# Two mixture rows per token: stored apart and added after loading, or added by the scatter itself

**Profile.** One profiled execution on the slowest core, in us unless ns is written; L12 is line 12 of the kernel. 1 busy time (PEld: TensorE's weight loads), 2 busy tenths in 40 slices (PEclk: granted clock), 3 DMA queues, 4 the chain that ended last, 5 costly groups with the idle time before them and its releaser, 6 DMA issues. The chain is left out here.

```text
span 1086.1 us, 18063 instructions
## 1 busy us (share of the span) xinstructions
PE 964.3 (89%) x5606; PEld 631.9 (58%) x5608; DVE 854.7 (79%) x1910; ACT 619.4 (57%) x1248; POOL 568.8 (52%) x631
## 2 busy tenths in 40 slices
PE   5679999999999999999999946899997999999950
PEld 4443344343434434378888835655656888888850
DVE  7568999999999999145555548799993999999975
ACT  6117888888888888733333316233334667766642
POOL 7220588644434430025555546388781677767770
PEclk9999999999999999999999975699997999999985
DMA  6835757454453541236666643034313576667719
GB/s 208 308 104 175 210 160 210 141 156 149 161 169 114 183 125 38 88 114 207 198 189 198 198 114 89 25 115 129 92 40 100 192 218 201 217 210 215 223 55 237
DMA packets 121521, 170.37 MB, mean 157 GB/s; under 512 B 18801, under 2 KB 80594, under 8 KB 118354
## 3 DMA queue, kind: packets, MB, share of 16 engines
q1 hardware_dynamic: 94290, 110.94, 34.8%
q0 software_dynamic: 18688, 54.08, 14.6%
q10 hardware_dynamic: 8448, 4.20, 1.6%
HBM read 106.71 MB, written 63.76 MB: 157 GB/s over the span
## 5 line engine op out<-in xcount | busy, mean ns | idle before, releaser
L1667 DVE TENSOR_REDUCE nmax<-ps 128x1 f32<-128x512 f32 x512 | 324.2, 681 | 40.0 <-PE ps L1028 38.4
L1297 ACT ACTIVATE stage<-ps 128x512 f32<-128x512 f32 x512 | 274.4, 594 | 60.7 <-PE ps L1022 54.7
L841 POOL DMA_INDIRECT token_y<-stage,ids_now x184 | 181.1, 984 | 132.7 <-DVE stage L1723 59.4
L1028 PE MATMUL ps<-stage,stage 32*128 32x512 f32 x512 | 183.9, 505 | 15.6 <-DVE nmax L1667 11.1
L797 POOL DMA_INDIRECT slots_x<-xn,pos x128 | 154.4, 1206 | 40.7 <-issue 39.6
L1022 PE MATMUL ps<-stage,stage 32*128 32x512 f32 x512 | 167.1, 480 | 8.6 <-ACT stage L1297 6.9
L1168 PEld LDWEIGHTS ps<-stage,stage 128*128 128x128 f32 (+1 forms) x1288 | 165.0, 191 | 13.7 <-DVE stage L1791 2.1
L1168 PE MATMUL ps<-stage,stage 128*128 128x128 f32 (+1 forms) x1288 | 171.2, 276 | 1.5 <-DVE stage L1791 1.5
L1022 PEld LDWEIGHTS ps<-stage,stage 32*128 32x128 f32 x512 | 68.3, 181 | 148.6 <-ACT stage L1297 131.5
L324 PE MATMUL ps<-stage,stage 128*128 128x512 f32 x322 | 141.1, 438 | 3.6 <-issue 3.6
L1123 PE MATMUL ps<-stage,stage 128*32 128x512 f32 x1024 | 136.4, 605 | 0.0
(11 more groups left out here) (225 smaller groups left out, 1538.1 us busy)
## 6 DMA issues: line engine op xcount, KB each, us to landing
stage<-halves_w SPq DMA_DIRECT2D x23, 1024.0 KB, 5.2
stage<-halves_w SPq DMA_DIRECT2D x23, 704.0 KB, 4.6
stage<-slots_x SPq DMA_DIRECT2D x46, 260.0 KB, 2.9
stage<-q_halves SPq DMA_DIRECT2D x32, 256.0 KB
halves_w<-stage POOLq DMA_DIRECT2D x16, 512.0 KB
k_halves<-stage SPq DMA_DIRECT2D x24, 256.0 KB
q_halves<-stage SPq DMA_DIRECT2D x24, 256.0 KB
stage<-k_halves SPq DMA_DIRECT2D x128, 48.0 KB
```

What stands on the lines that cost most here:

```text
L841: pool.indirect_dma_start(out=token_y, out_offset=bass.IndirectOffsetOnAxis(ap=ids_now[:, r, q:q + 1], axis=0), in_=ysb[:, r, q, :], in_of ...
L1028: pe.matmul(ps[:, (0, 1, 7)[bank_of(i)], :], head_rows(Qs, g2, j2)[:, t * P:(t + 1) * P], head_rows(Ks, g2, j2), start=True, stop=True).th ...
L1297: act.activation(probs[:, t % 2, j, :], ps[:, 2 + bank_of(i), :], ACT.Exp, scale=SCALE).then_inc(exp_set, 1)
L1667: dve.tensor_reduce(nmax[:, g % 2, at:at + 1], ps[:, (0, 1, 7)[bank_of(i)], :], AX, ALU.max, negate=True).then_inc(max_set, 1)
```

**Timings so far.**

| what | value |
|---|---|
| median of 3 runs | 1092.17 us (1085.03 to 1101.16) |
| profiled execution, its own time | 1087.96 us |
| its span | 1086.1 us |
| busy share | PE 89%, DVE 79%, ACT 57%, POOL 52% |
| scatters of results (L841) | 184, of 984 ns mean, first at 477.2 us, last at 1059.7 us |
| loads of results | 16 + 16, at 642.2 to 1072.6 us |
| DMA in slices 1 to 4 of 40 (27 us each) | 208, 308, 104, 175 GB/s |
| DMA by the software queue | 54.08 MB, 14.6% of 16 engines |

**Reference program.**

```python
# block 0
xn = _layernorm(x)
s  = attention(xn)                                   # softmax attention, 16 heads
y  = top-2 experts of xn: (gelu(xt @ w1[e]) * (xt @ v1[e])) @ w2[e]
g  = _silu(sum_k weight_k * y_k + bias)              # two rows per token, summed
x  = x + s * g
# block 1: linear attention; experts with biases and a layer norm of their own
g  = _silu(einsum('te,eth->th', c, y))               # two rows per token, summed, no bias
x  = x + s * g
```

**Change tried.**

`token_y` becomes one tensor per block with one row per token. A DMA at the start writes the bias (block 0) or zero (block 1) to all 4096 rows of each, 2 x 2 MB, from one SBUF row per partition, in SyncE's queue after the first store of the halves and before the first load of them. The scatter adds onto the rows. A token's two choices lie in different tiles, so the scatter of tile i now also waits until all four DMAs of tile i-1 have landed. The combination loads one row per token (eight loads of 256 KB), and VectorE's addition is gone; the silu reads the loaded rows. Block 0's weighting is one VectorE operation per tile in place of four. The row numbers are written to `xn` once and not per choice and block.

```diff
+        def begin_sums(eng):
+            for L, row in enumerate((fbias_bc, zero_row)):
+                eng.dma_start(token_y[L][TOKEN_ROW:TOKEN_ROW + TOKENS, :].rearrange("(p a) d -> p a d", p=P),
+                              spread(row[:, :], 1, [P, TOKENS // P, D])).then_inc(ld_b, 16)
...
             sp.wait_ge(ks_const, GROUPS)
+            begin_sums(sp)
             steps(sp, attend)
...
                     if 0 in part:
                         pool.wait_ge(ids_now_set[L], i + 1)
+                        if i >= 1:
+                            pool.wait_ge(y_stored[L][1 - r], 64 * ((i + r) // 2))
...
                         pool.indirect_dma_start(
-                            out=token_y, out_offset=bass.IndirectOffsetOnAxis(ap=ids_now[:, r, q:q + 1], axis=0),
-                            in_=ysb[:, r, q, :], in_offset=None).then_inc(y_stored[L][r], 16)
+                            out=token_y[L], out_offset=bass.IndirectOffsetOnAxis(ap=ids_now[:, r, q:q + 1], axis=0),
+                            in_=ysb[:, r, q, :], in_offset=None, compute_op=ALU.add).then_inc(y_stored[L][r], 16)
...
             norm_and_scatter(0)
+            pool.wait_ge(ld_b, 16 * (N_B + 2))
             experts(0)
...
-                for b in range(SEQS):
-                    if b >= 4:
-                        sp.wait_ge(z_ready[L], b - 3)
-                    load_output(sp, b, 0)
+                for b in range(0, SEQS, 2):
+                    load_output(sp, L, b)
...
-                act.wait_ge(z_ready[L], b + 1)
-                if b + 4 < SEQS:
-                    load_output(act, b + 4, 1)
+                act.wait_ge(gathered[b], 16 * (L + 1))
...
-                act.activation(sg[:, r, :, :], zg[:, r, :, :], ACT.Silu).then_inc(silu_set[L], 1)
+                act.activation(sg[:, r, :, :], yg[:, b, :, :], ACT.Silu).then_inc(silu_set[L], 1)
...
-                    for q in range(4):
-                        ins = dve.scalar_tensor_tensor(ysb[:, r, q, :], ps[:, 5 + r, q * P:(q + 1) * P],
-                                                       wrow[:, r, q:q + 1], fbias_bc[:, :], ALU.mult, ALU.add)
-                    ins.then_inc(y_read[L], 1)
+                    K = 4
+                    dve.tensor_tensor(ysb[:, r, 0:K, :], ps[:, 5 + r, 0:K * P].rearrange("p (q d) -> p q d", q=K),
+                                      spread(wrow[:, r, 0:K], 2, [P, K, D]), ALU.mult).then_inc(y_read[L], 1)
...
-                def weigh(b):
-                    r = b % 2
-                    dve.wait_ge(gathered[b % 4], 64 * L + 32 * (b // 4 + 1))
-                    if b >= 2:
-                        dve.wait_ge(silu_set[L], b - 1)
-                    dve.tensor_tensor(zg[:, r, :, :], yg[:, b % 4, 0, :, :], yg[:, b % 4, 1, :, :], ALU.add
-                                      ).then_inc(z_ready[L], 1)
```

More of the change, by code:

```diff
@@ L59, in build @@
     TOKENS, TOKEN_ROW = SEQS * SEQ, TILES * TILE
-    token_y = nc.dram_tensor("token_y", [TOKEN_ROW + 2 * TOKENS, D], F32, kind="Internal").ap()
+    token_y = [nc.dram_tensor(f"token_y{L}", [TOKEN_ROW + TOKENS, D], F32, kind="Internal").ap() for L in range(2)]
     halves_w = [nc.dram_tensor(f"halves_w{L}", [EXPERTS, P, 2, 2 * (F0, F1)[L]], F32, kind="Internal").ap()
@@ L105, in build @@
         fbias_bc = sb("fbias_bc", [P, D])
+        zero_row = sb("zero_row", [P, D])
         br_bc = sb("br_bc", [P, EXPERTS])
@@ L243, in build @@
         take(LOADS_AT)
-        yg = take(4, 2, QT, D)
-        zg = take(2, QT, D)
+        yg = take(SEQS, QT, D)
         sg = take(2, QT, D)
@@ L262, in build @@
         logit_mm, z_set, e_set = two("logit_mm"), two("z_set"), two("e_set")
-        hot_set, tot_mm, carry_set = two("hot_set"), two("tot_mm"), two("carry_set")
-        pos_mm, pos_set, scattered = two("pos_mm"), two("pos_set"), two("scattered")
+        hot_set, tot_mm, carry_set = two("hot_set"), sem("tot_mm"), two("carry_set")
+        pos_mm, pos_set, scattered = sem("pos_mm"), two("pos_set"), two("scattered")
         row_set, ids_set, ids_now_set = sem("row_set"), two("ids_set"), two("ids_now_set")
@@ L282, in build @@
         y_stored = [[sem(f"y_stored{L}{r}") for r in range(2)] for L in range(2)]
-        gathered = [sem(f"gathered{n}") for n in range(4)]
-        z_ready, silu_set, x_set = two("z_ready"), two("silu_set"), two("x_set")
+        gathered = [sem(f"gathered{n}") for n in range(SEQS)]
+        silu_set, x_set = two("silu_set"), two("x_set")
         rows_weighted, gated_set = sem("rows_weighted"), sem("gated_set")
@@ L358, in chunk_steps, with load_output @@
                 step(m, m, 0, lambda n, m=m: 0 <= m + n < TOK_TILES)
[L360 to L364, removed]
+        def load_output(eng, L, b):
+            at = TOKEN_ROW + b * SEQ
+            eng.dma_start(yg[:, b, :, :], token_y[L][at:at + SEQ, :].rearrange("(t p) d -> p t d", p=P)
+                          ).then_inc(gathered[b], 16)
+        def begin_sums(eng):
+            for L, row in enumerate((fbias_bc, zero_row)):
+                eng.dma_start(token_y[L][TOKEN_ROW:TOKEN_ROW + TOKENS, :].rearrange("(p a) d -> p a d", p=P),
+                              spread(row[:, :], 1, [P, TOKENS // P, D])).then_inc(ld_b, 16)
         def turned_bank(L, b):
@@ L640, in _ @@
             fill(kmask[:, :], 1.0)
+            pool.memset(zero_row[:, :], 0.0)
             pool.wait_ge(pool_con, 10)
@@ L789, in norm_and_scatter @@
                     pool.wait_ge(xn_set[L], SEQS)
-                    pool.iota(xn[:, :, D:D + 1], [[P, TOK_TILES], [0, 1]], base=TOKEN_ROW + n * TOKENS, channel_multiplier=1,
-                              allow_small_or_imprecise_dtypes=True).then_inc(row_set, 1)
+                    if L == 0 and n == 0:
+                        pool.iota(xn[:, :, D:D + 1], [[P, TOK_TILES], [0, 1]], base=TOKEN_ROW, channel_multiplier=1,
+                                  allow_small_or_imprecise_dtypes=True).then_inc(row_set, 1)
                     pool.wait_ge(pos_set[L], 1)
                     pool.tensor_copy(xn[:, :, D + 1:DX], wsel[:, :, n:n + 1]).then_inc(row_set, 1)
-                    pool.wait_ge(row_set, 4 * L + 2 * n + 2)
+                    pool.wait_ge(row_set, 2 * L + n + 2)
                     for t in range(TOK_TILES):
@@ L986, in totals @@
                                    start=True, stop=True)
-                mm.then_inc(tot_mm[L], 1)
+                mm.then_inc(tot_mm, 1)
             def positions(L, bank, col, pbank):
@@ L997, in positions @@
                 pe.matmul(ps[:, pbank, :], ones64[:, :], carry[:, :, :].rearrange("p c e -> p (c e)"),
-                          start=False, stop=True).then_inc(pos_mm[L], 1)
+                          start=False, stop=True).then_inc(pos_mm, 1)
             def attend(u, g, b, now):
@@ L1299, in attend @@
                         if isinstance(u, int) and u == -1 and (t, j) == (0, 3):
-                            act.wait_ge(tot_mm[0], 1)
+                            act.wait_ge(tot_mm, 1)
                             act.activation(tot[:, :], ps[0:CHOICES, 2, 0:EXPERTS], copy_f).then_inc(carry_set[0], 1)
                         if isinstance(u, int) and u == -1 and (t, j) == (1, 3):
-                            act.wait_ge(pos_mm[0], 1)
+                            act.wait_ge(pos_mm, 1)
                             act.activation(off[:, :], ps[:, 3, 0:EXPERTS], copy_f)
@@ L1422, in first_outputs @@
                     act.wait_ge(y_stored[L][r], 64 * ((TILES + 1 - r) // 2))
-                for b in range(4):
-                    load_output(act, b, 1)
+                for b in range(1, SEQS, 2):
+                    load_output(act, L, b)
             def gate(L, b):
                 r = b % 2
-                act.wait_ge(z_ready[L], b + 1)
-                if b + 4 < SEQS:
-                    load_output(act, b + 4, 1)
+                act.wait_ge(gathered[b], 16 * (L + 1))
                 if b >= 2:
                     act.wait_ge(x_set[L], b - 1)
-                act.activation(sg[:, r, :, :], zg[:, r, :, :], ACT.Silu).then_inc(silu_set[L], 1)
+                act.activation(sg[:, r, :, :], yg[:, b, :, :], ACT.Silu).then_inc(silu_set[L], 1)
             for b in range(SEQS + 1):
@@ L1629, in routing @@
                 choices(L)
-                dve.wait_ge(tot_mm[L], 1)
+                dve.wait_ge(tot_mm, L + 1)
                 link(dve.tensor_copy(tot[:, :], ps[0:CHOICES, 6, 0:EXPERTS]))
@@ L1636, in routing @@
                 chunk_head(chunk, 0, 1)
-                dve.wait_ge(pos_mm[L], 1)
+                dve.wait_ge(pos_mm, L + 1)
                 link(dve.tensor_copy(off[:, :], ps[:, 6, EXPERTS:2 * EXPERTS]))
@@ L1646, in routing @@
                 if L == 1:
-                    dve.wait_ge(z_ready[0], SEQS)
+                    dve.wait_ge(silu_set[0], SEQS)
                 dve.tensor_copy(pos[:, :], posf[:, :]).then_inc(pos_set[L], 1)
@@ L1877, in combine @@
                 if L == 1:
```

(9 more changed lines are left out.)

**After the run.** The edit cost 13.5% of the run time.

The changed kernel takes 1233.36 us (median of 10 runs, 1229.85 to 1254.16) against 1088.74 us before (10 runs): ratio 1.1345, 95% interval 1.1303 to 1.1386. It is 145 us slower, and above the range of the forecast.

What follows compares the result with a forecast made beforehand. The prediction took block 0 as bound by a chained scatter loop of about 8.5 us against TensorE's 7.29. Its terms, 26 + 13 + 9 - 14 = +34 us, led from 1092 to 1126 us; it predicted 1122, range 1088 to 1165.

Steps and rivals of the forecast that it cites:

- The head: Kernel start: 4 MB queued ahead of the attention's first loads, 14 us at 308 GB/s, of which +9 us counted.
- The loop of scatters: Block 0's experts: chained scatters loop in about 8.5 us against TensorE's 7.29; 22 tiles lose 1.2 us each, +26 us.
- the term for the three issue intervals: Block 0's tile: first to last of four scatter starts, taken as 3.82 us from the kernel before.
- The rest of the loop: Block 0's tile, after the last scatter's start: plain landing of 3.55 us plus 1 us estimated for adding.
- The plain landing of 3.55 us: Kernel's end: a lone plain scatter said to land 3.55 us after its start, 1058.45 to 1062.00.
- Block 1: Block 1's experts: 1.3 us of slack a tile, landing partly covered by POOL's work; 0.6 us lost per tile, +13 us.
- What comes back: Both blocks' combinations: half the loads and VectorE's additions go, -7 us at the end and about as much after block 0.
- The strongest way to the other side: Adding scatter lands like a plain one, head's 4 MB covered: 1082 us; chances: faster by over 2% 0.06, within 2% 0.36.
- The direction: Whole kernel: slower by over 2%, given a chance of 0.58.
- the 34 of the sum: Whole kernel: 26 + 13 + 9 - 14 = +34 us, from 1092 to 1126 us.

**Why the prediction was wrong.**

The main cause of the 145 us is the scatter of results, with 123 of them: the same kernel with plain scatters onto rows of their own and no wait between tiles took 1110.6 us, with the addition and the wait 1233.4. A scatter that adds holds POOL 1.56 us in place of 0.98, and each tile now also waits for the landing of the one before. The head's 4 MB are 25 us more, measured with plain scatters and no wait, and what the change gives back is 0 to 4.

**The loop of scatters.** The forecast saw that the wait for the previous tile makes a loop of three issue intervals and a landing, beside a TensorE period of 7.29 us, and that the addition would decide by how much it is longer. That mechanism is right. The step that failed is the term for the three issue intervals: it was left at the plain scatter's 3.82 us, and the addition was charged to the landing only, with 1 us, which made a loop of about 8.5 us. Measured are 10.0 us a tile in the median: the intervals take 5.6 us, since a scatter that adds holds POOL 1.56 us in place of 0.98. The rest of the loop came as forecast, 4.4 us from the last issue to the next tile against 4.55. So the 1.8 us of the intervals are the miss; over 22 periods block 0 lost 65 us (mean 10.17 against 7.22 us), not 26.

That the rest came right was in part luck. The plain landing of 3.55 us was read from 1058.45 to 1062.00, but the last scatter starts at 1059.71 and lands 2.29 us later; 1058.45 is the start of the one before it. Between a landing and the next tile's first scatter pass 0.78 us that the forecast did not have. With plain scatters and the wait kept, the two together are 3.0 to 4.6 us in block 0, 3.50 in the median.

**The two parts do not add up.** The wait alone (plain scatters) cost 38.5 us, 1149.0 against 1110.6. The addition alone (no wait) cost 55.3 us, 1165.8. Together they cost 122.8, 29 more than the sum. That is block 0's doing: there a tile takes 7.30 us with neither, 7.33 with the wait, 8.15 with the addition and 10.0 with both (medians). Each alone hides nearly or partly behind TensorE, and only what sticks out beyond its period costs time. By the traces the 22 periods of block 0 grew by 6, 21 and 65 us. In block 1 they grew by 36, 31 and 52 us, so there both together cost less than the sum.

**Block 1.** The forecast took 0.6 us a tile, 13 us, on the ground that POOL had 1.3 us of slack and that its own work would cover part of the landing. A tile went from 9.68 to 11.90 us, 53 us in all by the means. Two things were missed. With adding scatters and no wait a tile takes 10.9 us. And a landing here is dearer than the one at the kernel's end from which it was priced: with plain scatters the next tile's scatter started 6.4 us (median) after the start of the last issue, against 3.5 in block 0, so that the wait alone made the tile 11.4 us. It is not the addition that makes it dear, as with adding scatters the same distance is 5.0 us. The price was read at the end of the kernel, where the tiles' loads have ended, and used where they run: in the same plain run the last scatters of block 1's last three tiles land in 2.31, 2.25 and 2.24 us with no load and no such product beside them, and that of the tile before, beside two loads of 64 KB and a 128x512 product on POOL, in 4.07. So the 1 MB of weights that a tile loads is not needed to make a landing dear; which of the rest it is was not tried.

**The head.** The forecast computed 14 us for 4.2 MB at 308 GB/s and counted 9. Without the chained scatters the writes cost 25 us (1110.6 against 1085.6 with them moved behind the first loads), and TensorE's first wait for loads grew from 3.3 to 26.7 us. The step that failed was to divide the bytes by the rate of that stretch, as if that rate were free for them. Between 15 and 70 us the queue that clears the slots moved 6.12 of the 10.22 MB before, and beside the 4 MB its writes of 780 KB landed in 13.5 us in place of 9.9. The attention's first loads stood behind the 4 MB in SyncE's queue, and the second write landed 32.3 us after its issue.

**What comes back.** The forecast gave -14 us: 7 at each combination. With the scatters as before and the writes out of the way, the kernel took 1085.6 us, ratio 0.9983 (0.9961 to 1.0004) to before. At the end of the kernel the gain came as forecast: from the last landing to the end 17.7 us (1070.4 to 1088.1) in place of 24.1 (1062.0 to 1086.1), 6.4 us. After block 0 it turned into a loss of 4 us, 39.5 in place of 35.7 us from the first load to the end of the last root. With VectorE's addition gone, POOL's product over 128x512 starts as soon as its root ends, just ahead of VectorE's shift of 128x4, and that shift then takes 1.22 us in place of 0.16, in six of the eight sequences. When the product was made to wait for the shift, the shift took 0.16 us again and a sequence 3.4 us in place of 4.5. The Trainium skill, page "SBUF — State Buffer", section "Who interferes with whom", states that a VectorE instruction with two SBUF inputs contends with a GpSimd instruction that reads SBUF, that the port pair they share is an exclusive lock, and that issue order decides who blocks. By that rule the shift, which reads `mv` and `rstd`, waits out the 1.27 us product, and the trace agrees: the product started at 659.89 us and the shift at 659.96, and they ended together at 661.2.

**The rival side and the range.** The strongest way to the other side, an adding scatter that lands as fast as a plain one, did not happen: the kernel's last scatter lands 3.28 us after its start where the plain one took 2.29. The direction was right, slower by over 2%; the time, 1122 us with a range to 1165, was not. 145 us is over four times the 34 of the sum, since its three costs were all short at once, 65 for 26, 53 for 13 and 25 for 9, and of the 14 us of gain 0 to 4 came.

**What stays open.** With the scatters chained and adding, moving the 4 MB away from the head gained 6.7 us and not 25: the head came right, but the landings in block 1 took 2.6 us of waiting a tile in place of 1.7, which is 16.7 us. The waits were read in one trace, and what of the moved writes makes these landings longer was not tried; so the share of the head in the 1233.4 us itself is not settled. Nor was it tried what in the adding scatter lengthens POOL's issue. The packets of its queue grow by 112 for every 128 rows, and the issues are as long without the wait as with it, also for a tile's first scatter after 2.7 us of idle time; that the additional packets are the cause is only argued.

**What to carry to other kernels.**

Before an addition is moved into a scatter, price the scatter as a loop on the engine that issues it: all its issues, with the addition's own issue time, plus the landing as it is in that stage, against the period of the engine that bounds it. An order between additions onto the same row is a wait for a landing in every tile, and where another engine's period hides each of them alone, it costs much more together with longer issues than their sum (block 0). What is saved in a short stage at the end of a block (here 6 us) cannot pay for two or three microseconds in each of 46 tiles; and initial values should not stand in a queue ahead of the first loads of the kernel (25 us here, though moving them gained only 6.7 in the full change).

**What the runs showed of the hardware that I had not expected.**

- An indirect scatter of 128 rows of 512 bytes that adds holds POOL 1.56 us in place of 0.98, whether or not it has to wait for others, and its queue shows 112 packets more. POOL's small copy after it took 0.79 us in place of 0.20.
- From the start of the last issue to the first scatter that waits for its landing are, in the medians, 3.5 us for a plain scatter and 4.4 us for an adding one in block 0, but 6.4 and 5.0 us in block 1. In the last two waits of block 1 it is 3.1 and 3.0 us for plain scatters and 4.0 and 4.1 for adding ones.
- In block 1's experts VectorE's L1798 (128x512, both inputs in SBUF) took 999 ns in the mean in place of 736; one that started at 1050.81 us, 0.10 us behind POOL's product, took 2.21 us.
- The kernel's last plain scatter lands 2.29 us after the start of its issue (1059.71 to 1062.00), which is 1.33 us after the issue's end. The Trainium skill, page "DMA: Bandwidth & Descriptors", section "Anatomy of one DMA — SWDGE (gpsimd) path", gives about 2.0 us of fixed cost to a DMA on this path, most of it the receipt of the write from the target memory; the trace is near it for that one landing, and the 4.83 us measured in block 1 are far above it.
